# Attention of a MetaFormer block: three score units per product step in turn, unrolled, with wider sums

## The diff under test

The loop over bodies is unrolled, and heads, superblocks and steps become constants; the values are read in place from `v_sb`. TensorE alternates three score units with one and two product steps. VectorE adds 2048 queries at a time, in three groups per superblock. The denominators are turned by four full transposes in place of four matmuls against `block_rows`. Three score buffers and six probability buffers stay.

```diff
-    GROUPS = [9, 8, 8, 7]
+    GROUPS = [11, 11, 10]
-    DEN_AT = [13, 20, 28, KT + 2]
-    TURN_DEN_AT = KT + 5
-    TURN_AT = KT + 8
+    DEN_AFTER = [14, 25, 2]
+    TURN_DEN_AFTER = 5
+    TURN_AFTER = 8
...
-                    mm = nc.tensor.matmul(ps_o[j * D:(j + 1) * D, :], v_head[:, u, kt],
-                                          probs[:, prob_buf[m], j * TB:(j + 1) * TB],
+                    mm = nc.tensor.matmul(ps_o[j * D:(j + 1) * D, :], v_sb[:, kt, h * D:(h + 1) * D],
+                                          probs[:, m % NP, j * TB:(j + 1) * TB],
...
-                    mm = nc.tensor.matmul(ps_den[:, t * QB:(t + 1) * QB], den_raw[:, t * P:(t + 1) * P], block_rows[:],
-                                          start=True, stop=True)
+                    mm = nc.tensor.transpose(ps_den[:, t * P:(t + 1) * P], den_raw[:, t * P:(t + 1) * P], ident[:])
...
-            with pe.Fori(0, BODIES) as hp:
-                for m in range(STEPS):
-                    n, kt = m // KT, m % KT
-                    if m + 1 < STEPS:
-                        scores(m + 1, hp)
...
-                    products(m, hp)
...
+            for n in range(NSB):
+                unit, step = UNITS * n, KT * n
+                for _ in range(KT // 3):
+                    scores(unit)
+                    scores(unit + 1)
+                    scores(unit + 2)
+                    if step > 0:
+                        products(step - 1)
+                    scores(unit + 3)
+                    scores(unit + 4)
+                    scores(unit + 5)
+                    products(step)
+                    products(step + 1)
+                    unit, step = unit + 6, step + 3
+                scores(unit)
+                scores(unit + 1)
+                products(step - 1)
+                scores(unit + 2)
+                scores(unit + 3)
+                products(step)
...
-                    for half in range(HALVES if k >= 1 else 0):
-                        queries = slice(half * HQ, (half + 1) * HQ)
-                        dve.wait_ge(exp_done, START + HALVES * (STEPS * hp + m) + half + 1)
...
-                        nc.vector.tensor_tensor(group_sum[:, g % 2, queries], first, probs[:, prob_buf[m], queries],
-                                                ALU.add).then_inc(add_done, 1)
+                    dve.wait_ge(exp_done, HALVES * (m + 1))
...
+                    nc.vector.tensor_tensor(group_sum[:, (NG * n + g) % 2], first, probs[:, m % NP], ALU.add
+                                            ).then_inc(add_done, 1)
```

More of the change, by code:

```diff
@@ L484, in attention_phase, with adds_through @@
     SB = HW // (QB * TB)
[L485 to L488, removed]
+    STEPS = SB * KT
     HALVES = 2
     HQ = QB * TB // HALVES
+    UNITS = HALVES * KT
     NS = 3
-    ROUNDS = [6] * 18 + [5] * 4
-    NP = max(ROUNDS)
-    GROUPS = [9, 8, 8, 7]
+    NP = 6
+    GROUPS = [11, 11, 10]
     NG = len(GROUPS)
-    NSB = U * SB
+    NSB = HEADS * SB
     TS = TB // P
-    DEN_AT = [13, 20, 28, KT + 2]
-    TURN_DEN_AT = KT + 5
-    TURN_AT = KT + 8
[L503 to L516, removed]
-    def adds_with(m):
[L520 to L540, removed]
+    ADDS = KT - NG
+    DEN_AFTER = [14, 25, 2]
+    TURN_DEN_AFTER = 5
+    TURN_AFTER = 8
+    COPY_OUT_AFTER = 2
+    COPY_DEN_AFTER = 11
+    INVERT_AFTER = 6
+    NORM_AFTER = 9
+    group_of = [g for g, size in enumerate(GROUPS) for _ in range(size)]
+    group_start = [sum(GROUPS[:g]) for g in range(NG)]
+    def adds_through(m):
+        n, kt = m // KT, m % KT
+        return ADDS * n + kt - group_of[kt]
+    def adds_with(m):
+        return adds_through(m + (1 if m % KT in group_start else 0))
     with ExitStack() as ctx:
         sb, ps, sem = allocators(nc, ctx)
-        v_head = sb("v_head", [P, U, KT, D], F32)
         ones = sb("ones", [P, D], F32)
@@ L548, in attention_phase @@
         ident = sb("ident2", [P, P], F32)
-        block_rows = sb("block_rows", [P, QB], F32)
         out_raw = sb("out_raw", [P, TB], F32)
@@ L556, in attention_phase @@
         ps_den = ps("ps_den", [P, TB], F32)
-        k0_loaded = sem("k0_loaded")
-        k1_loaded = sem("k1_loaded")
+        even_loaded = sem("even_loaded")
+        odd_loaded = sem("odd_loaded")
         consts_set = sem("consts_set")
-        v_head_copied = sem("v_head_copied")
         s_ready = sem("s_ready")
@@ L574, in attention_phase @@
         block = ctx.enter_context(nc.Block())
-        head_loaded = [k0_loaded, k1_loaded]
+        head_loaded = [even_loaded, odd_loaded]
         LOADS = 6 * DMA
@@ L583, in _, with load @@
         def _(sp):
-            sp.sem_inc(head_loaded[0], LOADS)
-            def load(h, u):
-                for rows, part in ((0, 0), (2 * D, 1)):
+            def load(h):
+                u = h % 2
+                for rows, part in ((0, 0), (D, 0), (2 * D, 1)):
                     sp.dma_start(k_rows[rows:rows + D, u].bitcast(F32),
-                                 qk_dram[1, part, bass.ds(h * D, D), :].bitcast(F32)).then_inc(head_loaded[u], DMA)
-                sp.dma_start(k_rows[D:2 * D, u].bitcast(F32),
-                             qk_dram[1, 0, bass.ds(h * D, D), :].bitcast(F32)).then_inc(head_loaded[u], DMA)
+                                 qk_dram[1, part, h * D:(h + 1) * D, :].bitcast(F32)).then_inc(head_loaded[u], DMA)
@@ L592, in load @@
                 sp.dma_start(q_rows[0:2 * D, u].bitcast(F32),
-                             qk_dram[0, :, bass.ds(h * D, D), :].bitcast(F32)).then_inc(head_loaded[u], DMA)
+                             qk_dram[0, :, h * D:(h + 1) * D, :].bitcast(F32)).then_inc(head_loaded[u], DMA)
                 sp.dma_start(q_rows[2 * D:3 * D, u].bitcast(F32),
-                             qk_dram[0, 0, bass.ds(h * D, D), :].bitcast(F32)).then_inc(head_loaded[u], DMA)
+                             qk_dram[0, 0, h * D:(h + 1) * D, :].bitcast(F32)).then_inc(head_loaded[u], DMA)
@@ L596, in load @@
                 sp.dma_start(q_rows[3 * D:3 * D + 1, u].bitcast(F32),
[L597 to L607, removed]
@@ L608, in _ @@
-            sp.wait_ge(out_ready, START + NSB * (BODIES - 1))
+                             shift_dram[h:h + 1, :].bitcast(F32)).then_inc(head_loaded[u], DMA)
+            load(1)
+            for h in range(2, HEADS):
+                sp.wait_ge(s_ready, HALVES * STEPS * (h - 1))
+                load(h)
+            early = slice(0, (HEADS - 2) * D)
+            late = slice((HEADS - 2) * D, C)
+            sp.wait_ge(out_ready, NSB - 2 * SB)
             sp.dma_start(attn_tok[:, :, early], out_tok[:, :, early]).then_inc(out_stored, DMA)
@@ L610, in _ @@
             for s in range(SB):
-                sp.wait_ge(out_ready, START + NSB * BODIES - SB + s + 1)
+                sp.wait_ge(out_ready, NSB - SB + s + 1)
                 tiles = slice(s * KT // SB, (s + 1) * KT // SB)
@@ L617, in _ @@
         def _(pool):
-            def copy_v(h, u):
-                nc.gpsimd.tensor_copy(v_head[:, u], v_sb[:, :, bass.ds(h * D, D)]).then_inc(v_head_copied, 1)
             nc.gpsimd.memset(ident[:], 0.0).then_inc(ident_set, 1)
@@ L624, in _ @@
                                     pattern=[[-1, P]], channel_multiplier=1).then_inc(ident_set, 1)
-            pool.wait_ge(v_head_copied, 1)
             pool.wait_ge(ident_set, 2)
[L627 to L631, removed]
         @block.tensor
         def _(pe):
-            for counted in (pv_done, den_done, den_turned, turned):
-                pe.sem_inc(counted, START)
@@ L637, in _ @@
[L637 to L662, removed]
+            def scores(unit):
+                m, half = unit // HALVES, unit % HALVES
+                h, s, kt = m // STEPS, m // KT % SB, m % KT
+                if h > 0 and m % STEPS == 0 and half == 0:
+                    pe.wait_ge(head_loaded[h % 2], LOADS * ((h + 1) // 2))
+                if unit >= NS:
+                    pe.wait_ge(exp_done, unit - NS + 1)
+                for j in range(HQ // TB):
+                    q0 = (s * QB + half * (HQ // TB) + j) * TB
+                    mm = nc.tensor.matmul(ps_s[:, unit % NS, j * TB:(j + 1) * TB],
+                                          k_rows[:, h % 2, kt * P:(kt + 1) * P], q_rows[:, h % 2, q0:q0 + TB],
+                                          start=True, stop=True)
+                mm.then_inc(s_ready, 1)
@@ L663, in products @@
+            def products(m):
+                h, n, kt = m // STEPS, m // KT, m % KT
+                if kt == 0 and n > 0:
+                    pe.wait_ge(o_copied, n)
                 for j in range(QB):
                     if j % (QB // HALVES) == 0:
-                        pe.wait_ge(exp_done, START + HALVES * (STEPS * hp + m) + j // (QB // HALVES) + 1)
-                    mm = nc.tensor.matmul(ps_o[j * D:(j + 1) * D, :], v_head[:, u, kt],
-                                          probs[:, prob_buf[m], j * TB:(j + 1) * TB],
```

(192 more changed lines are left out.)

## The program it belongs to

```python
q = _l2norm(q)
k = _l2norm(k)
attn = jnp.einsum('bhsd,bhtd->bhst', q, k) * temperature[None]
attn = jax.nn.softmax(attn, axis=-1)
out = jnp.einsum('bhst,bhtd->bhsd', attn, v)
```

## The kernel as it stood

| what | value |
|---|---|
| median of 3 runs | 1985.13 us (1980.01 to 1987.38) |
| span of the profiled execution | 1981.5 us |
| that execution's own time | not listed apart from its span |
| TensorE busy (PE), share of the span | 1835.3 us, 93% |
| VectorE busy (DVE) | 1431.0 us, 72% |
| ScalarE busy (ACT) | 1384.2 us, 70% |
| granted TensorE clock, mean | 0.963 of full speed |
| from 700 to 1000 us: PE, DVE, ACT busy | 293.23, 260.14, 252.14 us of 300 |

### Its profile

How to read it: one execution, slowest core, us unless ns; L and a number is a source line. 1 busy time by engine, 2 the same in 40 slices (tenths; PEclk the granted TensorE clock), 3 DMA queues, 4 the chain that set the end, 5 groups by cost and what they waited for, 6 DMA issues and landing times. The chain is left out here.

```text
span 1981.5 us, 36946 instructions
## 1 busy us (share of the span) xinstructions
PE 1835.3 (93%) x11868; PEld 1091.4 (55%) x11869; DVE 1431.0 (72%) x1621; ACT 1384.2 (70%) x1787; POOL 265.8 (13%) x252
## 2 busy tenths in 40 slices
PE   7979999989999989999998999996948999999994
PEld 6853434433433433334433334335848999999994
DVE  6859889878889888898887888982383445454543
ACT  4548888878888887888887888882335565555541
POOL 2000000000000000000000000000004545455551
PEclk9989999999999999999998999997978999999997
DMA  3661020020011011002003000006504324343226
GB/s 108 211 218 35 1 44 22 1 46 21 1 27 39 1 36 31 1 11 55 1 19 111 1 1 1 1 12 230 196 0 123 86 48 98 66 99 73 45 45 189
DMA packets 70451, 116.78 MB, mean 59 GB/s; under 512 B 11477, under 2 KB 46037, under 8 KB 68821
## 3 DMA queue, kind: packets, MB, share of 16 engines
q1 hardware_dynamic: 55212, 94.68, 15.5%
q0 software_dynamic: 14400, 19.93, 6.1%
q10 hardware_dynamic: 688, 0.27, 0.0%
HBM read 68.06 MB, written 43.65 MB: 56 GB/s over the span
## 5 line engine op out<-in xcount | busy, mean ns | idle before, releaser
L764 ACT ACTIVATE probs<-ps_s 128x1024 f32<-128x1024 f32 x1024 | 993.7, 1025 | 174.7 <-PE ps_s L653 173.0
L820 DVE TENSOR_TENSOR group_sum<-group_sum,probs 128x1024 f32<-128x1024 f32 x768 | 885.4, 1218 | 15.0 <-ACT probs L764 13.3
L653 PE MATMUL ps_s<-q_rows,k_rows 128*128 128x512 f32 x2048 | 617.4, 423 | 33.5 <-issue 22.3
L653 PEld LDWEIGHTS ps_s<-q_rows,k_rows 128*128 128x128 f32 x2048 | 346.8, 189 | 485.3 <-ACT probs L764 404.3
L666 PE MATMUL ps_o<-probs,v_head 128*32 128x512 f32 x4096 | 556.3, 607 | 0.0
L820 DVE TENSOR_TENSOR group_sum<-probs 128x1024 f32<-128x1024 f32 x128 | 151.1, 1221 | 131.1 <-ACT probs L764 131.1
L1492 ACT ACTIVATE h_raw<-ps_h,b_cur 128x256 f32<-128x256 f32 x296 | 122.6, 465 | 160.9 <-PE ps_h L1448 156.2
L1531 DVE TENSOR_TENSOR h_parts<-h_raw,h_parts 128x512 fp32r<-128x512 f32 x148 | 102.2, 693 | 126.9 <-ACT h_parts L1497 126.9
L666 PEld LDWEIGHTS ps_o<-probs,v_head 128*32 128x32 f32 x4096 | 82.5, 108 | 196.5 <-issue 173.4
L1405 POOL DMA_INDIRECT acc<-y,s_cols x74 | 125.6, 1698 | 57.6 <-DVE y L1544 27.0
L619 POOL COPY v_head<-v_tokens 128x1024 f32 (+1 forms) x7 | 7.3, 1044 | 890.2 <-PE ps_o L666 890.0
(11 more groups left out here) (175 smaller groups left out, 1152.9 us busy)
## 6 DMA issues: line engine op xcount, KB each, us to landing
qk_parts<-parts SPq DMA_DIRECT2D x32, 512.0 KB, 3.4
w_raw<-W SPq DMA_DIRECT2D x16, 1024.0 KB, 5.4
k_rows<-qk_parts SPq DMA_DIRECT2D x21, 512.0 KB
x_blk<-x SPq DMA_DIRECT2D x16, 512.0 KB, 5.3
q_rows<-qk_parts SPq DMA_DIRECT2D x7, 1024.0 KB
a_blk<-attn SPq DMA_DIRECT2D x8, 512.0 KB, 4.7
acc<-x_res SPq DMA_DIRECT2D x8, 512.0 KB, 6.1
tok<-x_tok SPq DMA_DIRECT2D x8, 512.0 KB, 3.7
```

Of the source, the lines that this page charges most:

```text
L653: mm = nc.tensor.matmul(buffer[:, j * TB:(j + 1) * TB], k_rows[:, u, kt * P:(kt + 1) * P], q_rows[:, u, q0:q0 + TB], start=True, stop=True)
L764: nc.scalar.activation(probs[:, prob_buf[m], half * HQ:(half + 1) * HQ], ps_s[:, score_buf[n]], ACT.Exp).then_inc(exp_done, 1)
L820: nc.vector.tensor_tensor(group_sum[:, g % 2, queries], first, probs[:, prob_buf[m], queries], ALU.add).then_inc(add_done, 1)
```

## Measured

Faster: a run takes 4.2% less time than it did.

The changed kernel takes 1895.07 us (median of 4 runs, 1893.64 to 1905.16), the kernel before beside it 1982.57 us (1976.05 to 1987.38): 87.5 us less, a ratio of 0.958 (95% interval 0.9544 to 0.9616). The time lies inside the range of the prediction and 13 us under its likeliest value.

The account below looks back on a forecast made before the run. TensorE's program order bounds attention, with ScalarE limiting the gain; 26 us from the order, 14 from one denominator group fewer, 10 from slack, 6 from transposes and 21 from unrolling, about 77 us together, give 1908 us, range 1880 to 1950.

Parts of the forecast that it names:

- TensorE's order sets the pace before, and a round loses about 0.4 us on its two turns: In attention, turning costs 0.12 us to scores and about 0.27 back; TensorE's three steps fall from 6.36 to about 5.95.
- ScalarE and TensorE close a ring of 6.2 us for three steps: In attention, ScalarE's exponentials hold three steps to about 6.2 us: 0.16 us less, 26 us over 160 groups.
- Denominators use the slack behind a lone product step, perhaps 10 us: In attention, denominator groups now standing behind a lone product step use its slack, gaining perhaps 10 us.
- One denominator group less, 14 us: In attention, one denominator group fewer per superblock, at 0.88 us each, gives 14 us.
- Transposes, perhaps 6 us: In attention, turning denominators by transposes gives perhaps 6 us.
- Three body changes, 21 us: In the attention loop, unrolling removes three body changes, 7.17 us of empty TensorE each, about 21 us.
- VectorE stays below the pace, 67 us a superblock: In attention, 29 adds of at most 2.30 us take 67 us per superblock, under the expected 69; nearly a second limit.
- The way to end slower: In attention, score units wait singly for exponentials; three steps take 6.9 us, about 2020 us total; chance of slower 0.09.

## Looking back

### Why the prediction was right, and where its terms were off

The main cause of the 87.5 us is TensorE's order in attention. With the old order put back, and the copy of the output in its old place, the changed kernel took 1935.9 us in place of 1895.1, and a superblock 71.87 us in place of 69.40. Next comes unrolling: the kernel before, unrolled and otherwise left as it was, took 1958.2 us beside 1975.9. One denominator group less (1908.8 us with four groups again) and the transposes (0.47 us a superblock when undone) make up the rest. By pitches over 16 superblocks: 39 us for the order, 26 for the loop, 13.5 for the group, 7.5 for the transposes, together 86. That is a little too much for attention, which shrank by 82.1 us in the profiled executions: from the last but one normalisation to the last it gained 1.84 us (55.61 to 53.77) where a plain pitch gained 3.87, and up to the first it lost 0.5.

In what follows a round is one passage from score matmuls to products and back. The new order has two rounds where the old one had three: three score units and one product step, then three score units and two product steps. These two together are called a double round; 160 of them make up most of attention.

- **TensorE's order sets the pace before, and a round loses about 0.4 us on its two turns.** Borne out, though smaller: in the changed kernel six score matmuls take 1.58 us, where four took 1.12, and two product steps 1.86 us, where one took 1.00. Without a wait a double round would take 6.02 us (1.58 + 1.00 + 1.58 + 1.86) in place of 6.36, which is 0.34 less. The Trainium skill, TensorEngine Tiling (Array Packing), section Key Properties, says that changing the tiling mode drains TensorE; the trace agrees, with 1.00 us from products to scores but 0.88 us to denominators on the same narrow tiles. The weights loaded change at the same place (189 ns a load for scores, 108 for products), and no run parts the two.
- **ScalarE and TensorE close a ring of 6.2 us for three steps.** The mechanism was right: the sixth score unit waits for the third exponential, as said. It was mis-sized: the ring is 6.28 us, made of 0.10 from the third exponential to the sixth unit's weights, 0.66 from there to the products, 1.86 for two product steps, 0.85 from the next score matmul to its exponential, and 2.81 for three exponentials. The forecast counted 5.94 us of work and about 0.26 for the handovers; the ring needs 0.34 beside that work. So plain double rounds give 0.08 us each, 13 us in 160, where 26 were forecast.
- **Denominators use the slack behind a lone product step, perhaps 10 us.** A group behind a lone step costs 0.61 us in place of 0.86, a turn of the denominators or the output by transposes 0.15 in place of 0.41. With the two groups and both turns that stand so, that is about 16 us; the forecast was low. The third group follows two product steps and still costs 0.86 us; moving it behind a lone one was not tried.
- **Left out of the sum: the copy of the output.** In the kernel before, the first products of a superblock lasted 1.64 us in place of 1.00, since their second exponential stood on ScalarE behind the copy, which itself waited 0.55 us for the last products of the superblock before. With the new order the copy falls into ScalarE's idle time and TensorE does not wait. That is about 0.6 us a superblock, 9 to 10 us in 16. With the old order and the copy behind the third exponential TensorE waited 1.21 us for the output bank itself, and the kernel took 1942.6 us. The three parts, 13, 16 and 9 to 10, are the 39 us of the order; the 36 that were forecast came out nearly right by luck, because two terms that were off and one that was missing offset each other.
- **One denominator group less, 14 us.** Right: four groups again raise the pitch by 0.84 us, 13.5 us in 16.
- **Transposes, perhaps 6 us.** By the pitch 7.5 us.
- **Three body changes, 21 us.** The empty time on TensorE was about right (7.17, 6.77 and 8.37 us, together 22.3) but not the whole of it: over a plain pitch the three cost 26.6 us, of which unrolling leaves 0.7. After the first stop the granted TensorE clock was 0.50, the lower level of 1.2 GHz, from 442 to 446 us, and four score matmuls lasted 2.07 us in place of 1.20; unrolled, the same stretch shows no stop and a clock of 1.00. The Trainium skill, Runtime: NRT & Kernel Launch, section Instruction fetch mechanics, says that a taken branch out of the fetched window stalls until its target is loaded; the trace agrees in that the stop is there with the loop (8.73, 7.84 and 10.03 us) and gone without it (0.23 us over a plain pitch). That the stop is spent on this fetch, no run shows.
- **VectorE stays below the pace, 67 us a superblock.** This step failed. It was worked out from halves of 1024 queries at 1.15 us, which is the length of five divided by five and counts the last one's tail (they start every 1.14 us); the wide adds, each of which waits for the one before, start every 2.40 us, and VectorE's adds and normalisation fill the 69.4 us of a superblock. That it cost nothing was luck: with sums in halves, when VectorE waited 20 us in 600 again, the kernel took 1895.5 us. VectorE is the next limit of the changed kernel.
- **The way to end slower**, every score unit stalled singly, did not come about: the weights of one unit in six wait longer than at a turn, 0.43 us, which costs TensorE 0.27 us.

What stays open: with the matmuls for the denominators put back the time rose by 13.6 us, the pitch by only 7.5 us in 16. The rest lies behind attention, where nothing was changed; those stages took 631.1 to 639.8 us in the profiled executions of eight kernels that share them, so a few us of any single time here, the 87.5 too, may come from there. The parts were undone one at a time; that they add up is shown by the pitch alone, where 0.10 us of the 3.87 is left over.

### What to carry to other kernels

Where one engine alternates between two kinds of work, follow the ring through the other engine before counting the turns that a new order saves: here only 0.08 us of the 0.34 that TensorE could save in three steps came through it, and the order paid about twice as much by giving side work and the copy a place to hide as by its rounds. An operation made wider loses the overlap of two independent halves; look at the distance between dependent starts, not at the width, and take it from starts, not from a length divided by a count. And a loop that costs 9 us at each change of body is worth more, unrolled, than its empty time on one engine shows: the work behind the stop ran at the lower clock.

### What was not expected of the hardware

Dependent adds on VectorE, each on the sum that the last one left, start every 2.40 us at 2048 elements, while the first add of the next group, which needs no sum, starts 2.20 us after the last (722.43 and 724.63; in one group of three it was 2.32). Two chains of 1024 elements in turn need 2.27 us for the same elements. Four transposes of 128x128 take 0.41 us of TensorE between products and scores, four f32 matmuls with 128x128 weights and four columns 0.92 us: the trace lists eight weight loads and eight matmuls for these and four of each for the transposes. That the cost lies in the weights is a reading that no run tested.
